# A transformer block on one core: another order of work in its first group, in the step into the steady loop, and in two copies

### What is the reference?

```python
def _adaln(x, c, norm_w, scale_w, scale_b, shift_w, shift_b):
    sc = jax.nn.silu(c)
    shift = sc @ shift_w.T + shift_b
    scale = jnp.clip(sc @ scale_w.T + scale_b + 1.0, 0.1, 10.0)
    norm = jnp.maximum(jnp.linalg.norm(x, axis=-1, keepdims=True) * x.shape[-1] ** (-0.5), EPS)
    h = x / norm * norm_w
    return h * scale[:, None, :] + shift[:, None, :]

def _attention(x, attention_mask, qkv_w, proj_w, proj_b):   # 16 heads of 16
    ...
    attn = jnp.einsum('bhnd,bhmd->bhnm', q, k) * HEAD_DIM ** (-0.5)
    attn = jnp.where(mask == 0, -jnp.inf, attn)
    p = jax.nn.softmax(attn, axis=-1)
    out = jnp.einsum('bhnm,bhmd->bhnd', p, v).transpose(0, 2, 1, 3).reshape(B, N, C)
    return out @ proj_w.T + proj_b

def _mlp(x, w1, b1, w2, b2):                                 # 256 -> 2 x 1024 -> 256
    h = x @ w1.T + b1
    x1, x2 = jnp.split(h, 2, axis=-1)
    return jax.nn.silu(x1) * x2 @ w2.T + b2

x = x + _attention(_adaln(x, c, ...), attention_mask, qkv_w, proj_w, proj_b)
x = x + _mlp(_adaln(x, c, ...), w1, b1, w2, b2)
```

### Which lines change?

PE's first_group, with ACT's, POOL's and DVE's lists, runs two tiles at a time: the scores of the next tile stand ahead of the transposed scores of the one before, the maximum has two buffers, and its transpose gets banks of its own. POOL's lo halves of the weights wait for named points (x normalised, h1 split, maxima split). At the end of group 0, DVE does the second adaln ahead of the first masked scores of group 1, and gate and up of MLP chunk 0 come ahead of stage_x(1), whose steps all take the chunk one further on; the last step has one chunk less. V is placed in 8 passes of two tiles instead of 16 of one; both copies of transposed P are ACT's (DVE had the second); the first normalisation of x is DVE's; the modulation is reordered, and 12 of the matmuls that only keep the clock up are gone ahead of the first product.

```diff
-        ps_max = ps_a[:, 0, 2 * P:3 * P]
+        max_at = lambda n: ps_c[:, 1, 2 * P:3 * P] if n < 2 else ps_m[:, 0, 0:P]
...
                 else:
-                    pe.wait_ge(first_exp_done, n)
+                    pe.wait_ge(first_max_done, n)
+                if n > 1:
+                    pe.wait_ge(first_exp_done, n - 1)
...
                 pe.wait_ge(maxt_copied, t + 1)
+                pe.wait_ge(first_max_done, min(t + 2, TILES))
+                if t == TILES - 1:
+                    pe.wait_ge(first_exp_done, t)
...
+                lead = g == 1
                 for t in range(TILES):
+                    a, b = 2 * t + lead, 2 * t + 1 + lead
                     if t < TILES - 1:
-                        mlp_gate(m, 2 * t)
+                        mlp_gate(m, a)
                     p_transposed(g, t)
-                    mlp_up(m, 2 * t)
-                    mlp_gate(m, 2 * t + 1)
+                    mlp_up(m, a)
+                    if b < FJ:
+                        mlp_gate(m, b)
                     p_times_v(g, t)
-                    mlp_up(m, 2 * t + 1)
+                    if b < FJ:
+                        mlp_up(m, b)
                     if t + 2 < TILES:
                         scores(g, t + 2)
                     if t == 2:
-                        mlp_gate(m, 6)
+                        mlp_gate(m, b + 1)
                     if more and t == 3:
                         x_transposed(g + 1)
                     if t == 3:
+                        if m == 0:
+                            wait_w_lo(pe, W_CHUNKS - 2)
+                            wait_w_lo(pe, W_CHUNKS - 1)
                         mlp_down(m, 0, range(early(more)))
                     projection(g, t)
...
@@ -595,30 +612,40 @@
 
                 first_scores(0)
                 exp_table()
-                mask_table()
-                for t in range(TILES):
-                    max_transposed(t)
-                    scores_t(t)
-                    if t == 0:
-                        keep_warm(4)
-                    else:
-                        projection(0, t - 1)
-                    if t == 3:
-                        k_proj(1)
-                    if t + 1 < TILES:
-                        first_scores(t + 1)
-                    first_p_times_v(t)
-                    if t == 0:
-                        pe.wait_ge(mask_tab_copied, 2)
-                        keep_warm(4, ps_m)
-                    if t == 1:
-                        x_transposed(1, ps_m)
-                q_proj(1)
-                projection(0, TILES - 1)
+                keep_warm(3)
+                first_scores(1)
+                max_transposed(0)
+                mask_table(0)
+                scores_t(0)
+                keep_warm(4)
+                first_scores(2)
+                max_transposed(1)
+                mask_table(1)
+                scores_t(1)
+                first_p_times_v(0)
+                first_scores(3)
+                max_transposed(2)
+                projection(0, 0)
+                scores_t(2)
+                max_transposed(3)
+                first_p_times_v(1)
+                x_transposed(1, ps_m)
+                scores_t(3)
+                projection(0, 1)
+                first_p_times_v(2)
+                projection(0, 2)
+                first_p_times_v(3)
+                k_proj(1, (0,))
+                projection(0, 3)
+                k_proj(1, (1,))
+                q_proj(1, (0,))
+                x1_transposed(0)
+                q_proj(1, (1,))
                 scores(1, 0)
-                x1_transposed(0)
+                v_proj(1, range(TILES))
+                mlp_gate(0, 0)
                 scores(1, 1)
-                v_proj(1, range(TILES))
+                mlp_up(0, 0)
...
-            keep_warm(28)
+            keep_warm(16)
...
-            def v_placed(g):
+            def v_placed(g, i):
 
                 if g == 1:
                     act.wait_ge(vdiag_zeroed, TILES)
-                for t in range(TILES):
-                    act.wait_ge(v_done, TILES * g + t // 2 * 2 + 2)
-                    act.wait_ge(pv_done, TILES * (g - 1) + t + 1)
-                    for b in range(BT):
-                        src = v_bank(g, t)[b * SEQ:(b + 1) * SEQ].rearrange("p (j h d) -> p j h d", j=PAIRS, h=2)
-                        for hp in range(2):
-                            act.activation(v_diag[hp * SEQ:(hp + 1) * SEQ, t, :, b, hp, :], src[:, :, hp, :], ACT.Copy)\
-                                .then_inc(vdiag_built, 1)
+                act.wait_ge(v_done, TILES * g + 2 * i + 2)
+                act.wait_ge(pv_done, TILES * (g - 1) + 2 * i + 2)
+                for b in range(BT):
+                    src = ps_c[b * SEQ:(b + 1) * SEQ, i, :].rearrange("p (t j h d) -> p (t j) h d", t=2, j=PAIRS, h=2)
+                    dst = v_diag[:, 2 * i:2 * i + 2].rearrange("p t j b h d -> p (t j) b h d")
+                    for hp in range(2):
+                        act.activation(dst[hp * SEQ:(hp + 1) * SEQ, :, b, hp, :], src[:, :, hp, :], ACT.Copy)\
+                            .then_inc(vdiag_built, 1)
...
-            def p_first(g, t):
+            def p_copies(g, t):
 
                 n = TILES * g + t
                 act.wait_ge(pv_done, n)
-                act.wait_ge(pt_done, 2 * (n - TILES) + 1)
-                act.activation(p_t[:, 0].rearrange("p j (h q) -> p (j h) q", q=SEQ), ps_spt[:, 0:8, 1, :], ACT.Copy)\
-                    .then_inc(pt_first, 1)
+                for half, copied in enumerate((pt_first, pt_second)):
+                    act.wait_ge(pt_done, 2 * (n - TILES) + half + 1)
+                    act.activation(p_t[:, half].rearrange("p j (h q) -> p (j h) q", q=SEQ),
+                                   ps_spt[:, 8 * half:8 * half + 8, 1, :], ACT.Copy).then_inc(copied, 1)
...
+                if m == 0 and j < 2:
+                    wait_w_lo(act, W_CHUNKS - 2 + j)
...
             def first_group():
                 max_copy(0)
                 first_exps(0)
-                mask_copy()
+                mask_copy(0)
+                max_copy(1)
+                x_norms(1, (0, 1))
+                mask_copy(1)
+                first_exps(1)
+                x_norms(1, (2, 3))
+                max_copy(2)
                 w_split_hi(4)
-                max_copy(1)
-                first_exps(1)
-                x_norms(1)
-                max_copy(2)
                 first_exps(2)
+                max_copy(3)
                 x1_squares(0, 0)
                 w_split_hi(5)
-                max_copy(3)
+                first_exps(3)
                 x1_norm(0, 0)
+                x1_squares(0, 1)
                 h1_parts(1)
-                x1_squares(0, 1)
-                first_exps(3)
+                x1_norm(0, 1)
                 w_split_hi(6)
-                x1_norm(0, 1)
                 x1_squares(0, 2)
-                k_copy(1)
                 x1_norm(0, 2)
+                k_copy(1, (0,))
                 w_split_hi(7)
-                q_copy(1)
                 x1_squares(0, 3)
                 x1_norm(0, 3)
-                h2_parts(0)
-                v_placed(1)
+                k_copy(1, (1,))
+                q_copy(1, (0,))
+                h2_parts(0, (0,))
+                q_copy(1, (1,))
+                h2_parts(0, (1,))
+                v_placed(1, 0)
+                v_placed(1, 1)
+                gate_parts(0, 0)
                 exps(1, 0)
+                g_first(0, 0)
...
             x_squares(0)
-            x_norms(0)
             w_split_hi(0)
             w_split_hi(1)
             h1_parts(0)
             w_split_hi(2)
             first_k_copy()
             first_q_copy()
+            w_split_hi(3)
             first_v_copy()
-            w_split_hi(3)
             x_squares(1)
             first_group()
...
             def first_group():
                 x_power(1)
-                w_split_lo(3)
+                pool.wait_ge(max_split, 3)
                 w_split_lo(4)
                 v_cleared(0)
+                pool.wait_ge(max_split, 4)
+                w_split_lo(5)
                 x1_power(0, 0)
-                w_split_lo(5)
                 v_cleared(1)
                 x1_power(0, 1)
+                v_cleared(2)
+                pool.wait_ge(h1_lo_done, 2 * CK)
                 w_split_lo(6)
-                v_cleared(2)
                 x1_power(0, 2)
                 v_cleared(3)
                 x1_power(0, 3)
+                subtract_max(1, 0)
                 x_bias(1)
-                subtract_max(1, 0)
...
             pool.wait_ge(consts_ready, 1)
             x_power(0)
+            pool.wait_ge(x_normed, TILES)
             w_split_lo(0)
+            pool.wait_ge(h1_lo_done, CK)
             w_split_lo(1)
+            w_split_lo(2)
             pool.wait_ge(rows_loaded, 16)
             x_bias(0)
-            w_split_lo(2)
+            w_split_lo(3)
             first_group()
...
```

(144 more changed lines are left out.)

41 lines of the change are left out of this document (20 added, 21 removed).

### Where does the old version spend its time?

The page is one execution under the profiler, slowest core; times in us unless marked ns, Lnnn a source line. Parts: engine busy times, 40 slices in busy tenths (PEclk is TensorE's granted clock), DMA queues, the critical chain, the costliest instruction groups (busy, mean ns, idle before and its releaser), DMA issues.

```text
span 296.3 us, 7170 instructions
## 1 busy us (share of the span) xinstructions
PE 271.4 (92%) x3032; PEld 228.3 (77%) x3032; DVE 201.8 (68%) x295; ACT 157.1 (53%) x329; POOL 95.2 (32%) x94
## 2 busy tenths in 40 slices
PE   6999998396869999999999999999999999999995
PEld 6979876274747767898977668989777679988885
DVE  4782156926927998865589997853699976656553
ACT  4538443662464567644763948364565474144540
POOL 1580712245420563160235243332323532040000
PEclk9799689779689999999999999999999999999999
DMA  7252220200200000010120000010000000100002
GB/s 256 85 203 73 73 73 7 73 0 2 71 2 0 2 2 0 2 38 2 36 74 2 0 2 2 0 35 21 20 0 3 2 0 2 53 20 0 0 2 71
DMA packets 6655, 9.70 MB, mean 33 GB/s; under 512 B 992, under 2 KB 5344, under 8 KB 6624
## 3 DMA queue, kind: packets, MB, share of 16 engines
q1 hardware_dynamic: 6336, 8.70, 9.0%
q10 hardware_dynamic: 288, 0.56, 0.5%
HBM read 7.15 MB, written 2.10 MB: 31 GB/s over the span
## 4 chain that ended last, share of the span: by engine, by line
PE 77%; DVE 10%; ACT 5%; issue 5%; DMA 1%; POOL 1%; DVEq 0%; POOLq 0%
PE ps_m L286 27%; PE ps_m L553 12%; PE ps_a L286 10%; PE ps_c L503 5%; PE ps_a L469 4%; DVE h_full L1116 2%; PE ps_a L451 2%; PE ps_c L286 2%; PE ps_c L553 2%; PE ps_a L553 2%; DVE gate L1242 2%; PE ps_c L483 2%; DMA x_in<-x 1%; PE ps_c L492 1%; DVE h_full L1112 1%
## 5 line engine op out<-in xcount | busy, mean ns | idle before, releaser
L286 PE MATMUL ps_m<-h_hi,w_hi 128*128 128x512 f32 x116 | 51.4, 443 | 1.4 <-ACT gate L812 1.3
L818 ACT ACTIVATE g_hi<-gate 128x512 fp32r<-128x512 f32 x32 | 20.2, 633 | 50.8 <-DVE gate L1242 50.8
L286 PE MATMUL ps_m<-h_hi,w_lo 128*128 128x512 f32 x116 | 47.0, 406 | 0.0
L286 PE MATMUL ps_m<-h_lo,w_hi 128*128 128x512 f32 x116 | 46.8, 403 | 0.0
L957 POOL TENSOR_TENSOR g_lo<-gate,g_hi 128x512 fp32r<-128x512 f32 x12 | 15.5, 1288 | 59.6 <-ACT g_hi L818 59.6
L937 POOL TENSOR_TENSOR s_sb<-s_sb,s_max 128x1024 f32<-128x1024 f32 x12 | 22.9, 1906 | 26.6 <-DVE s_max L1185 26.6
L286 PEld LDWEIGHTS ps_m<-h_hi,w_hi 128*128 128x128 f32 x116 | 22.6, 195 | 8.1 <-ACT gate L812 2.7
L1242 DVE SCALAR_TENSOR_TENSOR gate<-w_raw,gate 128x512 f32<-128x512 f32 x32 | 27.9, 871 | 1.1
L553 PE MATMUL ps_m<-w_hi,g_hi 128*128 128x256 f32 x96 | 27.9, 291 | 0.0
L1234 DVE SCALAR_TENSOR_TENSOR gate<-ps_m,vec,gate 128x512 f32<-128x512 f32 x28 | 20.9, 748 | 9.8 <-PE ps_m L286 8.6
L553 PE MATMUL ps_m<-w_lo,g_hi 128*128 128x256 f32 x96 | 27.1, 282 | 0.0
(11 more groups left out here) (157 smaller groups left out, 657.0 us busy)
## 6 DMA issues: line engine op xcount, KB each, us to landing
w_raw<-weights SPq DMA_DIRECT2D x7, 512.0 KB, 3.7
x_in<-x SPq DMA_DIRECT2D x4, 512.0 KB, 3.5
out<-y SPq DMA_DIRECT2D x16, 128.0 KB, 1.7
s_sb<-mod_w ACTq DMA_DIRECT2D x1, 512.0 KB, 5.1
w_raw<-weights SPq DMA_DIRECT2D x1, 256.0 KB, 6.1
w_pr<-proj_w SPq DMA_DIRECT2D x1, 256.0 KB, 3.9
proj_b<-rows SPq DMA_DIRECT2D x1, 128.0 KB, 6.0
mlp_b<-rows SPq DMA_DIRECT2D x1, 128.0 KB, 4.2
```

Source lines behind the costliest of these rows:

```text
L286: last = pe.matmul(dst, lhs[a][:, k, lhs_at], rhs[b][:, k, rhs_at], start=(k == 0 and (a, b) == PARTS[0]), stop=(k == n - 1 and (a, b) == ...
L818: act.activation(g_hi[:, j, :], gate[:, j % 2, :], ACT.Copy).then_inc(g_hi_done, 1)
```

### How long did it take before?

| what | before |
|---|---|
| time, median of 2 runs | 298.47 us (297.84 to 299.09) |
| profiled execution: time, span | 298.08 us, 296.3 us |
| PE busy | 271.4 us (92%) |
| DVE, ACT, POOL busy | 201.8 us (68%), 157.1 us (53%), 95.2 us (32%) |
| chain that ended last: PE, DVE, ACT, issue | 77%, 10%, 5%, 5% |

### What happened to the run time?

Change in run time: -4.8%.

The changed kernel takes 284.7 us (median of 11 runs, 282.12 to 287.74) where the kernel before takes 297.92 us (median of 10): a ratio of 0.9518, with a 95% interval of 0.9474 to 0.9562. That is faster by 4.8%, 13 to 14 us, and inside the predicted range. Each ratio here is taken from the fast runs alone (two of these eleven, of 286.67 and 287.74 us, were in a slower state), so it is not the quotient of the two medians beside it. The profiled executions have spans of 296.3 us before and 281.4 us after, 14.9 us apart.

The account below looks back on a forecast made before the run. PE was taken to bound the kernel from about 94 us on, and the chain through DVE, ACT and POOL before that. The terms summed as 298.5 - 15 - 2.5 - 2 = 279 us, between 270 and 288 us.

Parts of the forecast that it names:

- The bound at the loop and in group 0: PE bounds from about 94 us on; before that the chain through DVE, ACT and POOL bounds group 0 and the step.
- the change acts mostly ahead of the loop: Group 0 and the step into group 1, 34 to 85.1 us: most of the gain, 15 us, was expected there.
- The term for group 0: Group 0 and the step into group 1: two tiles in flight and a shorter tail save 15 of at most 19.7 us.
- The step into group 1: Group 0's tail, within the 15 us: adaln first, eight V passes (about 2 us less), MLP chunk 0 fills PE's wait.
- The term for the start: Before group 0: holding back POOL's weight split and shorter normalisation and modulation save about 2.5 us.
- The two shift additions: In the start, beside POOL's weight split: from 3.56 to about 1.4 us with the split held back, 2 us off the chain.
- The term for the loop: Three attention stages, PE idle about 1.9 us each: DVE loses four copies per stage to ACT, saving 2 us in all.

### Why the prediction came out right, and which of its terms did not

**Main cause of the outcome.** The kernel is faster by 4.8% (284.7 us beside 297.92 us), and most of it comes from two edits in the loop: DVE does the masked scores of a tile one step earlier, and ACT makes both copies of transposed P. With these two alone, and all else as before, the kernel took 290.63 us beside 300.26 us, 2.9% less. The three stages of attention and MLP fell from 37.9, 36.3 and 35.8 us to 33.9, 33.8 and 33.8 us, with PE busy throughout (some of the first stage's share is the clock, 0.80 in its first 8.7 us before and 1.00 with the two edits). The start, group 0 and the step into the loop give the rest: the first transposed P of group 1 starts 4.9 us earlier in the changed kernel.

**How the two edits act.** Before, the third tile's step of each stage had this in the chain of waits (start, us, what):

```profile
168.25 0.71 issue
168.97 1.06 PE ps_a L469 x8
170.03 1.41 PE ps_m L286 x6
171.44 0.02 issue
171.47 0.76 DVE gate L1234
172.23 0.02 issue
172.25 1.99 DVE gate L1242
...
174.80 0.67 ACT w_raw L811
175.47 0.58 ACT gate L812
176.06 0.04 issue
176.10 1.67 PE ps_m L286 x6
```

PE waits before the transposes, which need the next tile's masked scores, and then for a gated product (DVE's last step on an MLP chunk before its split) of 1.99 us that takes 0.69 us elsewhere. That product starts at 172.25 us, while POOL is subtracting the maximum, until 173.69 us:

```profile
171.78 1.91 POOL L937 TENSOR_TENSOR s_sb<-s_sb,s_max 128x1024 f32<-128x1024 f32 x1
```

With the masked scores a step earlier and both copies on ACT, the same step in the changed kernel has no gap. The product starts no sooner, 3.4 us after the first of the transposes (158.01 us) where it was 3.3 us, but the subtraction comes 3.85 us after it instead of 2.8 us, and so 0.46 us behind the product (DVE's timeline, then POOL's):

```profile
161.40 0.69 DVE L1296 SCALAR_TENSOR_TENSOR gate<-w_raw,gate 128x512 f32<-128x512 f32 x1
```

```profile
161.86 1.99 POOL L975 TENSOR_TENSOR s_sb<-s_sb,s_max 128x1024 f32<-128x1024 f32 x1
```

The seven gated products of that stage average 691 ns instead of 989. By the Trainium skill (SBUF — State Buffer, section "Who interferes with whom") a DVE operation with two SBUF inputs contends with a GpSimd (POOL) operation that reads SBUF, and the order in which they are issued decides which of them waits. The trace agrees: the gated product reads two SBUF tiles, is stretched where the subtraction started first and takes 0.69 us where it started first itself; the DVE operation just ahead of it (L1234), with one input from PSUM, stays at 0.74 to 0.76 us in every step of both traces. With the masked scores moved alone, the kernel took 295.81 us (ratio 0.9855), about half of the gain: PE's waits before the transposes were gone, but in two of the three stages the subtraction still started with the product or just ahead of it, and the product took 2.44 us; in the third the product was 0.09 us ahead, took 0.69 us, and the stage was 33.79 us. So the masked scores take PE's waits away, and with the copy moved as well the subtraction falls behind the product in all three stages, by 0.5 to 1.1 us. ACT then makes one more copy ahead of the squares that a power of POOL waits for, and that power stands ahead of the subtraction: a likely reason, read from the lists and the traces and not tested by itself. Nor was the copy moved alone.

**The bound at the loop and in group 0 was right.** The prediction said that PE bounds the loop and waits bound group 0 and the step into group 1. Both traces show it. That the change acts mostly ahead of the loop was wrong: of the 14.9 us between the two traces 4.9 lie there.

**The term for group 0 was mis-sized.** It took three quarters of 19.7 us, the idle time and the lost clock between 34 and 85.1 us: 15 us. Measured were 3.3 us (4.9 us less 1.6 us of the start). From the first maximum to the last addition group 0 took 41.3 us before (27.86 to 69.20) and takes 38.1 us (26.17 to 64.25). The step that failed is that idle time could be filled because more work was at hand. The changed order does two tiles' scores first, and the first reciprocal starts at 37.92 us where it started at 37.84 us, although the group begins 1.7 us earlier. Nor did the lost clock come back whole: 0.78 was granted from 50 to 60 us and 0.80 from 60 to 75 us. Each tile still goes through one buffer for P times V: reciprocal, product, projection, addition, next P times V. In the changed kernel's chain the last round, from reciprocal to reciprocal, takes 7.5 us. Its second half runs over POOL: the last tile's P times V is done at 58.4 us, but its reciprocal stands in DVE's list behind a small operation that waits for a weight split and a power:

```profile
52.38 1.77 DVE sum_inv L1220
...
54.17 0.43 DVE o_t L1224
...
54.65 1.15 PE ps_c L511 x4
...
55.82 0.43 DVE x L1266
56.24 0.61 DVE h_lo L1179
...
56.92 2.35 POOL w_lo L1002
59.28 0.51 POOL x_pow L983
...
59.81 0.04 DVE x_inv L1280
...
59.88 1.76 DVE sum_inv L1220
```

Neither link alone gives the whole. With the small powers ahead of POOL's weight splits of 2.35 us the group took 37.8 us; with copies of 0.42 us for the four reciprocals (which leaves out the division), 35.8 us. The changed kernel took 38.1 us at a granted clock of 0.89 over the group; the kernel without the MLP chunk ahead, whose group 0 is the same, took 39.3 us at 0.80, nearer to the 0.82 and 0.81 of these two. So the powers bring 0.3 to 1.6 us, and the copies 2.3 to 3.5 of the 5.4 us taken away. What would bring the rest of the 15 us stays open: a second buffer for P times V wasn't tried.

**The step into group 1 was mis-sized too.** The prediction let MLP chunk 0 fill PE's wait. From group 0's last addition to the first transposed P it takes 16.0 us (64.25 to 80.21), as before (15.9 us), and 13.8 us without the chunk ahead; but without it the whole is no slower (ratio to before 0.9484 beside 0.9518). So adaln first and the eight passes for V (3.20 us, 4.71 us before) gain some 2 us in the step, the chunk uses them, and the next stage gives only 0.7 us back (32.95 us beside 33.65 us without the chunk ahead), since ACT waits 2.0 us for a POOL subtraction that the shifted chunks put behind another power.

**The term for the start was somewhat high.** 2.5 us were forecast and 1.6 us came (first product at 16.28 instead of 17.89 us). The two shift additions fell from 3.65 to 1.28 us as forecast, but a modulation step of two tiny operations now takes 2.26 us, beside a weight split on POOL from 9.37 to 11.72 us. The holds themselves earn nothing: with them taken out the kernel took 284.11 us, ratio 0.9527.

**The term for the loop was far too low.** Of PE's 1.9 idle us per stage (1.9, 1.9 and 1.4 us in the three) a third was taken, 2 us in all, for the copies alone; the masked scores and the collision with POOL were not in it. The stages of groups 2 and 3 alone gave 4.9 us (36.33 + 35.81 - 2 x 33.61), and all that comes after group 1's first transposed P gave 10.0 us (14.9 less 4.9): the idle time went whole, PE's busy time fell too (34.4 to 33.6 us for the same matmuls at full clock), and the first stage gained most. That the sum came out near is luck: a term too high by 12 us and one too low by 8 us stood in it together.

### What carries over to other kernels?

Idle time of an engine in a stretch is not a share to be counted on (here group 0 and its step gave 3.3 of 19.7 us, and the loop's stages more than their idle time): follow the loop that each tile must go through, and ask what a second tile in flight can't pass. In a steady loop, look for the one operation that is long in one step and short in the others, and for what the neighbouring engine does in those microseconds, and which of the two starts first; a wait taken out of each step and some tenths of a microsecond in that order were worth more here than the hole at the start. A piece of work moved ahead has to be followed to where it lands, since its own chain (here a lo half on POOL) moves with it.

### What was not expected of the hardware?

A DVE operation of a few hundred nanoseconds can take as long as POOL's pass beside it: a cast of 128x16 took 2.41 us instead of 0.17 us while a weight split ran on POOL from 41.04 to 43.39 us, and two operations on 128x32 took 2.26 us instead of 0.39 us. In the changed kernel's timeline of DVE:

```profile
35.42 0.17 DVE L1211 CAST m_hl<-s_max 128x16 fp32r<-128x16 f32 x1
...
41.48 2.41 DVE L1211 CAST m_hl<-s_max 128x16 fp32r<-128x16 f32 x1
```

PE's granted clock in group 0 also differs between executions of kernels that share that part's code: 1.00 and 0.81 in the stretch from 32 to 50 us, for the changed kernel and for the one without the chunk ahead. The group took 38.1 us in the one and 39.3 us in the other, so differences of about a microsecond between single traces prove nothing.
